# Transposed rows kept in device memory between two stages, on one core

## Chip, core and metric

The kernel runs on one core of a Trainium2 chip. The metric is the device time of one execution in microseconds; the median of the runs counts.

## The reference

Two layers are applied to x of shape (2, 2048, 256), 4096 rows in all. The change touches the first layer only:

```
xn = layernorm(x)
# branch 1: linear attention and a gated network
q, k, v = split(xn @ Wqkv + bqkv);  qp = elu(q) + 1;  kp = elu(k) + 1
kv = kp^T v (per batch);  k_sum = sum(kp)
attn = (qp kv) / (qp . k_sum + 1e-6)
x1 = layer_norm(xn + attn, g1, b1)
out1 = layer_norm(x1 + (silu(x1 Wg + bg) * (x1 Wu + bu)) Wd + bd, g2, b2)
# branch 2: a network on values rounded to four-bit numbers, blocks of 16
fp4(x) = blockwise quantise and dequantise
out2 = fp4(silu(fp4(xn) wgq^T) * (fp4(xn) wuq^T)) wdq^T
x = x + out1 + out2
```

The second layer is softmax attention with 16 heads plus a light and a routed heavy network; its stages follow in the same order in both kernels.

## The kernel before

Rows are worked on in tiles of 128, four tiles to a group (GROUP = 4, N4 = 512 rows), so there are NT = 32 tiles and NG = 8 groups. A tile's channels lie as CC = 2 blocks of 128. Two stages make up the first layer; each is a block in which every engine runs its own list of instructions, and the stage ends when all have.

**The key-value stage** (phase_kv, L116) goes over the tiles in steps, with each job some steps behind the one before it: VectorE takes statistics (step), normalises tile step - 4, TensorE transposes tile step - 5 (turn), ScalarE copies it out of PSUM into xT (copy_turn, step - 6), TensorE multiplies it by the key and value weights (project, step - 7), VectorE adds the bias (bias, step - 8), ScalarE keeps v (keep_v, step - 8) and takes exp and relu of k (exp, step - 9), VectorE joins them (finish_k, step - 10) and TensorE adds up kp^T v (sums, step - 11). Between them the weights of the second branch are rounded on VectorE and transposed on TensorE. All loads from device memory, x in 8 pieces (load_x) and the weights, are issued by SyncE (SP). Here xT holds four tiles and is overwritten tile by tile.

**The mix stage** (phase_mix, L455) goes over the groups. MIX_STEPS lists TensorE's and ScalarE's steps of a group; MIX_TURN (L434) is the body of a loop of 7 turns in which the steps marked 1 belong to the next group. The steps are:

- TX: transposes xn (128 channels each) for the query product; Q: the query product, one half of the channels each, evacuated by ScalarE with Exp and Relu
- XQ: transposes the rounded rows of tile n; F: gate and up products of branch 2, tile n // 2, half n % 2; HT: transposes the rounded product of tile n (two uses of a buffer); FD: its down product
- N: qp kv for two tiles; TY: transposes the normalised rows of branch 1; G: its gate and up products, six blocks; D: its down product for tile n

PSUM is shared out by use: pairs of banks (PAIR_USE, two pairs) for Q, F, N and G, two turning buffers (TURN_USE) for TX, TY, XQ and HT, two output banks (OUT_USE) for FD and D. Step n of a kind may start when the previous user of its buffer has been evacuated. The head of the stage (MIX_HEAD) runs the first steps of group 0, MIX_LAST the last group without a next one.

VectorE has its own order (turn, L840): for group i, F's products are gated (gate_f, L751) and rounded (round_h, L758); G's are gated (gate_g); FD's and D's outputs are added (add_f, add_d); between them, for the next group, norm_x (L728) writes xn, round_x (L735) rounds it in two halves, q_elu (L744) joins Q's two evacuations, attend (L767) divides by the denominator. In the order of that list round_x(0) follows round_h(3) and add_f(2); then come gate_g(4), gate_g(5), add_f(3), round_x(1), q_elu(0), q_elu(1), add_d(0) and gate_f of the next group's first half.

xn is needed by TX (transposed), by round_x and by attend. The key-value stage computes the same transposed rows as TX does.

Of the kernel before, what the change touches and what calls it, by code (L numbers as in the profile page):

```python
# [115 lines left out]
def phase_kv(nc, w, T, NT):  # L116
# [5 lines left out]
    with ExitStack() as c:  # L122
# [4 lines left out]
        WIDE = 2 * C  # L127
        amax, scale, inv = (sb(n, [P, WIDE // BLOCK]) for n in ("amax", "scale", "inv"))
        qy, qm = sb("qy", [P, WIDE]), sb("qm", [P, WIDE])
        xn, xT = sb("xn", [P, 2 * G, C]), sb("xT", [P, G, CC, P])  # L130
        kb, ek, rk, kp = (sb(n, [P, G, C]) for n in ("kb", "ek", "rk", "kp"))
        vb = sb("vb", [P, G, C + 1])
        st, ve = sb("st", [P, 2 * G, 6]), sb("ve", [P, 2, G])
# [3 lines left out]
        bank = [c.enter_context(nc.psum_tensor(f"a_wt{k}", [P, 512], F32)) for k in range(2)]  # L137
        (var_ready, pow_ready, xn_ready, turned, xT_copied, kv_ready, k_biased, v_kept, k_exp, kp_ready, kv_summed, sums_kept) = (sem(n) for n in (
            "var_ready", "pow_ready", "xn_ready", "turned", "xT_copied", "kv_ready", "k_biased", "v_kept", "k_exp", "kp_ready", "kv_summed", "sums_kept"))
        x_loaded = [sem(f"x_loaded{g}") for g in range(NG)]  # L140
        wkv_loaded, gate_loaded, up_loaded, down_loaded, bias_loaded, turn_loaded, col_loaded, loaded = (sem(n) for n in (
            "wkv_loaded", "gate_loaded", "up_loaded", "down_loaded", "bias_loaded", "turn_loaded", "col_loaded", "loaded"))
        rounded, weight_turned, weight_copied, dve_order, const_set, ident_zero, ident_set = (sem(n) for n in (
            "rounded", "weight_turned", "weight_copied", "dve_order", "const_set", "ident_zero", "ident_set"))

# [45 lines left out]
        def after(eng, event, n):  # L191

            if n > 0:
                eng.wait_ge(event, n)

        @blk.sync
        def _(sp):
            count = {}
            def by_rows(dst, src, rows, event):
                whole = rows // P  # L200
                sp.dma_start(dst[:, 0:whole, :], src[0:whole * P, :].rearrange("(m p) c -> p m c", p=P)).then_inc(event, 16)
                if rows % P:
                    sp.dma_start(dst[0:rows % P, whole, :], src[whole * P:rows, :]).then_inc(event, 16)

            def load_x(g):
                sp.dma_start(T["x"][:, g * G:(g + 1) * G, :], x_in[g * G:(g + 1) * G, :, :].rearrange("n p c -> p n c")).then_inc(x_loaded[g], 16)

            def load_row(dst, src, lo, hi, event):
                sp.dma_start(dst, src[lo:hi].partition_broadcast(P)).then_inc(event, 16)

            load_x(0)
            by_rows(T["wqkv"][:, :, C:3 * C], w["Wqkv"][:, C:3 * C], C, wkv_loaded)
            load_row(*T["rows"][0], bias_loaded)
            load_x(1)
            by_rows(nat["gate"], w["fp4_gate"], HF, gate_loaded)
            by_rows(nat["up"], w["fp4_up"], HF, up_loaded)
            load_x(2)
            by_rows(nat["down"], w["fp4_down"], C, down_loaded)
            load_x(3)
            sp.dma_start(nat["w1l"][:, :], w["w1_l"]).then_inc(turn_loaded, 16)  # L220
            by_rows(nat["w2l"], w["w2_l"], C, turn_loaded)
            by_rows(nat["w1h"], w["w1_h"], 1024, turn_loaded)
            load_x(4)
            by_rows(nat["w2h"], w["w2_h"], C, turn_loaded)
            load_x(5)
            by_rows(T["wqkv"][:, :, 0:C], w["Wqkv"][:, 0:C], C, loaded)
            by_rows(T["wg"], w["Wg"][:, 0:WHOLE], C, loaded)
            load_x(6)
            by_rows(T["wu"], w["Wu"][:, 0:WHOLE], C, loaded)
            by_rows(T["wgu"][:, :, 0:LAST], w["Wg"][:, WHOLE:WHOLE + LAST], C, loaded)  # L230
            by_rows(T["wgu"][:, :, LAST:UP_AT + LAST], w["Wu"][:, WHOLE + LAST - UP_AT:WHOLE + LAST], C, loaded)
            by_rows(T["wd"], w["Wd"], T["HG"], loaded)
            load_x(7)
            for row in T["rows"][1:]:
                load_row(*row, loaded)
            by_rows(T["wqkv1"][:, :, 0:3 * C], w["W_qkv1"], C, loaded)
            by_rows(T["wproj"], w["W_proj"], C, loaded)
            sp.wait_ge(loaded, 16 * (9 + len(T["rows"]) - 1))

        @blk.tensor  # L240
        def _(pe):
# [7 lines left out]
            def project(t):  # L249
                pe.wait_ge(xT_copied, t + 1)  # L250
                after(pe, v_kept, t - 1)
                for ch in range(CC):
                    last = pe.matmul(mm[t % 2][:, :], xT[:, t % G, ch, :], T["wqkv"][:, ch, C:3 * C], start=ch == 0, stop=ch == CC - 1)
                last.then_inc(kv_ready, 1)

            def sums(t):
# [31 lines left out]
        def _(act):  # L288
# [9 lines left out]

            def copy_turn(t):
                act.wait_ge(turned, t + 1)  # L300
                after(act, kv_ready, t - G + 1)
                act.copy(xT[:, t % G, :, :], tp[t % 2][:, :, :]).then_inc(xT_copied, 1)

            def keep_v(t):
                act.wait_ge(k_biased, t + 1)
# [23 lines left out]
            for step in range(NT + KV_LAST_LAG):  # L329
                if 0 <= step - 6 < NT:  # L330
                    copy_turn(step - 6)
                if 0 <= step - 8 < NT:
                    keep_v(step - 8)
                if 0 <= step - 9 < NT:
                    exp(step - 9)
                for n in unit_at[step]:
                    copy_weights(n)
# [14 lines left out]
        def _(dve):  # L352
# [4 lines left out]

            def stats(t):
                if t % G == 0:
                    dve.wait_ge(x_loaded[t // G], 16)  # L360
                    dve.wait_ge(o.sem, o.n)
                dve.bn_stats(st[:, t % (2 * G), :], T["x"][:, t, :]).then_inc(o.sem, o.one())

# [61 lines left out]


WHOLE, LAST, UP_AT = 640, 42, 64
MIX_HEAD = [("TX", 0), ("TX", 1), ("XQ", 0), ("Q", 0), ("Q", 1), ("F", 0), ("F", 1), ("XQ", 1), ("N", 0), ("N", 1), ("HT", 0)]
MIX_BODY = [("F", 2), ("FD", 0), ("F", 3), ("TY", 0), ("XQ", 2), ("TY", 1), ("F", 4), ("G", 0), ("G", 1), ("HT", 1), ("F", 5), ("FD", 1), ("XQ", 3),
            ("G", 2), ("G", 3), ("F", 6), ("HT", 2), ("F", 7), ("FD", 2), ("G", 4), ("G", 5), ("HT", 3)]  # L430
MIX_TAIL = [("FD", 3), ("D", 0), ("D", 1), ("D", 2), ("D", 3)]
MIX_STEPS = MIX_HEAD + MIX_BODY + MIX_TAIL

MIX_TURN = [(k, n, 0) for k, n in MIX_BODY] + [  # L434
    ("TX", 0, 1), ("TX", 1, 1), ("FD", 3, 0), ("XQ", 0, 1), ("Q", 0, 1), ("Q", 1, 1), ("D", 0, 0), ("F", 0, 1), ("D", 1, 0), ("F", 1, 1), ("XQ", 1, 1),
    ("D", 2, 0), ("N", 0, 1), ("D", 3, 0), ("N", 1, 1), ("HT", 0, 1)]
MIX_LAST = [(k, n, 0) for k, n, ahead in MIX_TURN if not ahead]
PAIR_USE, OUT_USE, TURN_USE = {}, {}, {}
for _kind, _n in MIX_STEPS:
# [3 lines left out]
        PAIR_USE[_kind, _n] = len(PAIR_USE)  # L443
    if _kind in ("FD", "D"):
        OUT_USE[_kind, _n] = len(OUT_USE)
    if _kind in ("TX", "TY", "XQ"):
        TURN_USE[_kind, _n] = len(TURN_USE)
    if _kind == "HT":
        TURN_USE["H", _n, 0] = len(TURN_USE)
# [5 lines left out]
def phase_mix(nc, T, NG):  # L455
# [5 lines left out]
    with ExitStack() as c:  # L461
# [20 lines left out]
                     var_ready0=1, var_ready1=1, rstd_ready0=1, rstd_ready1=1, z_ready0=GROUP, z_ready1=GROUP, x1b_ready=GROUP, hT_ready=6, hq_ready=GROUP,  # L482
                     f_added=GROUP, y2_ready=GROUP, x_ready=GROUP)
        S = {n: Uses(sem("m_" + n), k) for n, k in names.items()}
        dve_order, pool_order = sem("m_dve_order"), sem("m_pool_order")
        blk = c.enter_context(nc.Block())

        def pair_of(*use):
            n = PAIR_USE[use]
# [3 lines left out]
        def _(pe):  # L493
# [19 lines left out]
                pe.wait_ge(S["turn_copied"].sem, S["turn_copied"].now(i, TURN_USE[use] + 1))  # L513

            def step(kind, n, i):
                if kind == "TX":
                    b = turn_for(i, kind, n)
                    for t in range(GROUP):
                        if n == 0:
                            pe.wait_ge(S["xn_ready"].sem, S["xn_ready"].now(i, t + 1))  # L520
                        last = pe.transpose(b[:, t, :], xn[:, t, n * P:(n + 1) * P], T["ident"][:, :])
                    last.then_inc(S["turned"].sem, 1)
                elif kind == "TY":
                    b = turn_for(i, kind, n)
                    for t in range(GROUP):
                        if n == 0:
# [2 lines left out]
                    last.then_inc(S["turned"].sem, 1)  # L529
                elif kind == "Q":  # L530
                    b = pair_for(i, kind, n)
                    for ch in range(CC):
                        copied(i, "TX", ch)
                        last = pe.matmul(b[0][:, :], T["wqkv"][:, ch, n * P:(n + 1) * P], xT[:, ch, :], start=ch == 0, stop=ch == CC - 1)
                    last.then_inc(S["pair_ready"].sem, 1)
                elif kind == "XQ":
# [67 lines left out]
        def _(act):  # L604
# [4 lines left out]
                return act.copy(dst, tp[n % 2][0:rows, 0:k, :])  # L609

            def step(kind, n, i):
                if kind == "TX":

                    act.wait_ge(S["pair_ready"].sem, S["pair_ready"].before(i, PAIR_USE["Q", 1] + 1))
                    copy_turn(i, xT[:, n, :].rearrange("p (a b) -> p a b", b=P), (kind, n)).then_inc(S["turn_copied"].sem, 1)
                elif kind == "TY":
# [104 lines left out]
        def _(dve):  # L721
# [5 lines left out]

            def norm_x(i, group):  # L728
                for t in range(GROUP):
                    dve.wait_ge(S["turned"].sem, S["turned"].before(i, TURN_USE["TX", 1] + 1))  # L730
                    dve.tensor_scalar(xn[:, t, :], flat(T["x"][:, bass.ds(group * GROUP + t, 1), :]), T["mv"][:, bass.ds(group * GROUP + t, 1), 0],
                                      T["rstd"][:, bass.ds(group * GROUP + t, 1)],
                                      ALU.subtract, ALU.mult).then_inc(S["xn_ready"].sem, 1)
# [1260 lines left out]
def build_program(nc, a, out):  # L1994
# [9 lines left out]
    with ExitStack() as ctx:  # L2004
# [15 lines left out]
        with ExitStack() as c0:  # L2020
# [12 lines left out]
                         (T["bvc"], a['L1_attn_b_qkv'], 2 * C, C), (T["b1h"], a['L1_ffn_b1_h'], 0, 1024)]  # L2033
            T["consts"] = [(T["minus_half"][:, :], -0.5)]
            sb(c0, "kv", [P, 2, CC, C + 1]); sb(c0, "mv", [P, NT, 2]); sb(c0, "rstd", [P, NT])
            phase_kv(nc, w, T, NT)
            phase_mix(nc, T, NG)
        T["qkT"] = nc.dram_tensor("qk_parts", [2, 2, QK_PARTS, C, S_], BF16, kind="Internal").ap()
# [34 lines left out]
```

## Time and profile before

| what | value |
|---|---|
| median of 3 runs | 2117.89 us (2117.14 to 2124.28) |
| the profiled execution | 2123.53 us, span 2121.8 us |
| TensorE matmuls (PE) | busy 1977.0 us, 93% |
| TensorE weight loads (PEld) | 846.8 us, 40%, beside the matmuls |
| VectorE (DVE) | 934.9 us, 44% |
| ScalarE (ACT) | 1399.5 us, 66% |
| GpSimd (POOL) | 289.2 us, 14% |
| key-value stage | 0 to about 134 us |
| mix stage | about 134 to 796 us |
| device memory over the span | 34 GB/s |

Shares are means over the whole span; the stages have different limits. A matmul row's time runs from its start to a modelled end, so two in a row overlap a little, and the distance from start to start is the better price. A transpose on TensorE is listed as a MATMUL with t_ident.

### The profile page before, as it was taken

To read this page: it belongs to the slowest core of one execution; us is meant where nothing else is said; L and a number is where in the kernel's file an instruction comes from. 1 tells how busy PE (TensorE), PEld (TensorE's weight loads), DVE (VectorE), ACT (ScalarE), POOL (GpSimd) and SP (SyncE) were. 2 spreads that over 40 slices of the span, in tenths; PEclk is the share of its full clock that TensorE was granted. 3 is DMA by queue.
4 is the path that set the end of the run, shared out by engine and by line. 5 is a ranking of instruction groups with operands and counts; after the bars stand their busy time and mean duration, and the time that the engine had idled before them with its cause. 6 is when DMAs were issued, how large, how long until landed. Compare 5 with 4: busy or idle time off the path is not lost. (4 is left out here: it accounts for less than half of the span.)

```text
span 2121.8 us, 31684 instructions
## 1 busy us (share of the span) xinstructions
PE 1977.0 (93%) x10095; PEld 846.8 (40%) x10095; DVE 934.9 (44%) x2376; ACT 1399.5 (66%) x1944; POOL 289.2 (14%) x321
## 2 busy tenths in 40 slices
PE   6889999999999977886999999999999999999998
PEld 3545665665665644553222222222222222222237
DVE  7857878878878857785123330230000000000003
ACT  2433333333333313777899999999999999999962
POOL 1002303303303313555000000001000000000000
PEclk9999999999999998898999999999999999999999
DMA  9000000000000001234100100101101101101005
GB/s 276 1 1 1 1 0 0 0 0 0 0 0 0 0 1 38 100 125 157 34 25 22 31 22 25 31 16 51 31 15 30 30 15 30 30 15 30 16 0 169
DMA packets 60362, 72.58 MB, mean 34 GB/s; under 512 B 13422, under 2 KB 51864, under 8 KB 60280
## 3 DMA queue, kind: packets, MB, share of 16 engines
q1 hardware_dynamic: 55608, 69.93, 10.9%
q0 software_dynamic: 576, 1.57, 0.2%
q10 hardware_dynamic: 4096, 0.02, 0.2%
q8 instruction: 47, 0.77, 0.2%
q14 instruction: 35, 0.29, 0.0%
HBM read 45.40 MB, written 26.08 MB: 34 GB/s over the span
## 5 line engine op out<-in xcount | busy, mean ns | idle before, releaser
L1500 ACT ACTIVATE s_e<-s_sc 128x1024 f32<-128x1024 f32 (+1 forms) x1056 | 979.9, 1003 | 46.9 <-PE s_sc L1531 39.6
L1544 PE MATMUL s_ob<-s_e,s_v 128*32 128x512 f32 x4096 | 546.9, 606 | 0.1
L1655 DVE COPY s_o<-s_ob 128x512 f32<-128x512 f32 x32 | 22.1, 692 | 665.6 <-PE s_ob L1544 665.6
L1531 PE MATMUL s_sc<-t_q,t_k 99*128 99x512 bf16 x1024 | 270.7, 384 | 13.1 <-DMA t_q<-softmax_shift 11.2
L1531 PE MATMUL s_sc<-s_q,s_k 99*128 99x512 bf16 x1024 | 271.0, 381 | 0.0
L1531 PEld LDWEIGHTS s_sc<-t_q,t_k 99*128 99x128 bf16 x1024 | 80.0, 98 | 263.2 <-ACT s_e L1500 188.6
L1531 PEld LDWEIGHTS s_sc<-s_q,s_k 99*128 99x128 bf16 x1024 | 78.4, 97 | 258.4 <-ACT s_e L1500 202.9
L1544 PEld LDWEIGHTS s_ob<-s_e,s_v 128*32 128x32 f32 x4096 | 80.7, 108 | 218.4 <-ACT s_e L1500 130.7
L662 ACT ACTIVATE m_th<-m_mm,t_bg 128x512 f32<-128x512 f32 (+1 forms) x48 | 33.0, 687 | 129.2 <-PE m_mm L586 125.6
L652 ACT ACTIVATE m_tf<-m_mm 128x352 f32<-128x352 f32 x64 | 29.7, 463 | 128.1 <-PE m_mm L548 128.0
L572 PE MATMUL m_out<-t_wdq,m_hqT 128*128 128x256 f32 (+1 forms) x384 | 94.4, 387 | 1.2 <-ACT m_hqT L609 1.2
L592 PE MATMUL m_out<-t_wd,m_hT 128*128 128x256 f32 (+1 forms) x384 | 94.5, 388 | 0.0
L548 PE MATMUL m_mm<-t_wgq,m_xqT 128*128 128x352 f32 x256 | 90.3, 475 | 3.9 <-DVEq L781 3.9
L548 PE MATMUL m_mm<-t_wuq,m_xqT 128*128 128x352 f32 x256 | 86.2, 459 | 0.0
L572 PEld LDWEIGHTS m_out<-t_wdq,m_hqT 128*128 128x128 f32 (+1 forms) x384 | 69.6, 189 | 23.8 <-issue 12.1
L592 PEld LDWEIGHTS m_out<-t_wd,m_hT 128*128 128x128 f32 (+1 forms) x384 | 69.3, 189 | 23.8 <-issue 15.3
L756 DVE TENSOR_TENSOR m_hf<-m_tf,m_uf 128x352 f32<-128x352 f32 x64 | 44.4, 703 | 73.3 <-ACT m_uf L653 70.2
L586 PE MATMUL m_mm<-m_x1T,t_wg 128*128 128x512 f32 x160 | 76.0, 597 | 0.0
L586 PE MATMUL m_mm<-m_x1T,t_wu 128*128 128x512 f32 x160 | 75.2, 592 | 0.0
L609 ACT COPY m_hqT<-m_tp 128x512 f32<-128x512 f32 x64 | 24.3, 435 | 74.3 <-PE m_tp L566 74.1
L1906 POOL DMA_INDIRECT x_rows<-o_routed,t_slot_row x4 | 4.1, 1018 | 470.7 <-DVE o_routed L1974 470.7
L1006 PE MATMUL p_qk<-t_wqkv,p_xT 128*128 128x512 f32 x128 | 68.0, 658 | 0.0
(305 smaller groups left out, 2596.3 us busy)
## 6 DMA issues: line engine op xcount, KB each, us to landing
qk_parts<-p_partsT SPq DMA_DIRECT2D x48, 256.0 KB, 3.1
t_q<-qk_parts SPq DMA_DIRECT2D x96, 64.0 KB
t_k<-qk_parts SPq DMA_DIRECT2D x96, 64.0 KB
s_q<-qk_parts SPq DMA_DIRECT2D x96, 64.0 KB
s_k<-qk_parts SPq DMA_DIRECT2D x96, 64.0 KB
t_x<-in_L_attn_x SPq DMA_DIRECT2D x8, 512.0 KB, 9.4
xn_rows<-p_xn SPq DMA_DIRECT2D x8, 512.0 KB, 3.8
x_rows<-t_x SPq DMA_DIRECT2D x8, 512.0 KB, 2.9
```

Of the source, the lines that this page charges most:

```text
L548: last = pe.matmul(b[j][:, 0:HALF], xqT[:, t % 2, ch, :], wt[:, ch, half * HALF:(half + 1) * HALF], start=ch == 0, stop=ch == CC - 1)
L572: last = pe.matmul(b[:, 0:C], hqT[0:rows, m, :], T["wdq"][0:rows, m, :], start=m == 0, stop=m == len(FB) - 1)
L586: last = pe.matmul(b[j][0:rows, :], wt[:, ch, r0:r0 + rows], x1T[:, ch, :], start=ch == 0, stop=ch == CC - 1)
L592: last = pe.matmul(b[:, 0:C], hT[0:rows, m, n * P:(n + 1) * P], T["wd"][0:rows, m, :], start=m == 0, stop=m == len(GB) - 1)
L609: return act.copy(dst, tp[n % 2][0:rows, 0:k, :])
L652: act.activation(tf[:, half, :], pair[pk][0][:, 0:HALF], ACT.Silu)
L662: act.activation(th[0:rows, n % 2, :], pair[pk][0][0:rows, :], ACT.Silu, bias=T["bg"][0:rows, n:n + 1])
L756: dve.tensor_tensor(hf[:, half * HALF:(half + 1) * HALF], tf[:, half, :], uf[:, half, :], ALU.mult).then_inc(S["f_gated"].sem, 1)
L1006: last = pe.matmul(qkb[t % 2][:, :], xT[:, t % G, ch, :], T["wqkv1"][:, ch, 0:2 * C], start=ch == 0, stop=ch == CC - 1)
L1500: act.activation(ex_of(s)[:, 0:n], sc[s % BANKS_][:, 0:n], ACT.Exp, scale=D ** -0.5).then_inc(S["exp_done"].sem, 1)
L1531: last = pe.matmul(sc[s % BANKS_][:, j * 512:(j + 1) * 512], ks[h][:, kt * P:(kt + 1) * P], qs[h][:, qc * 512:(qc + 1) * 512], start=True, ...
L1544: last = pe.matmul(ob[h][32 * qc:32 * qc + 32, :], vh[h][:, kt, :], ex_of(s)[:, j * 512:(j + 1) * 512], start=kt == 0, stop=kt == KT - 1)
```

## The change

The key-value stage keeps its transposed rows: xT becomes two buffers of a group each (twice the room), and when a group's four tiles are copied, ScalarE issues a store of 512 KB to a new tensor xT_rows in device memory. In the mix stage SyncE, which had nothing to do there, loads group i's transposed rows into xT, as soon as Q of the group before has read it. The steps TX on TensorE and ScalarE are gone, and so are their uses of the turning buffers and VectorE's wait for them. In the loop, Q0 of the next group moves from behind XQ0 to directly behind HT3, ahead of FD3. In load_x eight semaphores become four, with a wait for the load four pieces earlier.

```diff
-        xn, xT = sb("xn", [P, 2 * G, C]), sb("xT", [P, G, CC, P])
+        xn, xT = sb("xn", [P, 2 * G, C]), sb("xT", [P, 2, CC, N4])
...
             def load_x(g):
-                sp.dma_start(T["x"][:, g * G:(g + 1) * G, :], x_in[g * G:(g + 1) * G, :, :].rearrange("n p c -> p n c")).then_inc(x_loaded[g], 16)
+                after(sp, x_loaded[g % 4], g // 4 * 16)
+                sp.dma_start(T["x"][:, g * G:(g + 1) * G, :], x_in[g * G:(g + 1) * G, :, :].rearrange("n p c -> p n c")).then_inc(x_loaded[g % 4], 16)
...
             sp.wait_ge(loaded, 16 * (9 + len(T["rows"]) - 1))
+            for k in range(2):
+                sp.wait_ge(xT_out[k], NG // 2 * 16)
...
             def copy_turn(t):
                 act.wait_ge(turned, t + 1)
-                after(act, kv_ready, t - G + 1)
-                act.copy(xT[:, t % G, :, :], tp[t % 2][:, :, :]).then_inc(xT_copied, 1)
+                g = t // G
+                after(act, kv_ready, t - 2 * G + 1)
+                if g >= 2 and t % G == 0:
+                    act.wait_ge(xT_out[g % 2], g // 2 * 16)
+                act.copy(xT[:, g % 2, :, t % G * P:(t % G + 1) * P], tp[t % 2][:, :, :]).then_inc(xT_copied, 1)
+
+            def store_turned(g):
+                act.wait_ge(xT_copied, G * (g + 1))
+                act.dma_start(T["xT_rows"][g, :, :], xT[:, g % 2, :, :].rearrange("p c n -> p (c n)")).then_inc(xT_out[g % 2], 16)
...
                     keep_v(step - 8)
+                if 0 <= step - 9 < NT and (step - 9) % G == 0:
+                    store_turned((step - 9) // G)
                 if 0 <= step - 9 < NT:
                     exp(step - 9)
...
-MIX_HEAD = [("TX", 0), ("TX", 1), ("XQ", 0), ("Q", 0), ("Q", 1), ("F", 0), ("F", 1), ("XQ", 1), ("N", 0), ("N", 1), ("HT", 0)]
+MIX_HEAD = [("XQ", 0), ("Q", 0), ("Q", 1), ("F", 0), ("F", 1), ("XQ", 1), ("N", 0), ("N", 1), ("HT", 0)]
...
 MIX_TURN = [(k, n, 0) for k, n in MIX_BODY] + [
-    ("TX", 0, 1), ("TX", 1, 1), ("FD", 3, 0), ("XQ", 0, 1), ("Q", 0, 1), ("Q", 1, 1), ("D", 0, 0), ("F", 0, 1), ("D", 1, 0), ("F", 1, 1), ("XQ", 1, 1),
+    ("Q", 0, 1), ("FD", 3, 0), ("XQ", 0, 1), ("Q", 1, 1), ("D", 0, 0), ("F", 0, 1), ("D", 1, 0), ("F", 1, 1), ("XQ", 1, 1),
...
+        @blk.sync
+        def _(sp):
+            for i in range(NG):
+                if i:
+                    sp.wait_ge(S["pair_ready"].sem, S["pair_ready"].now(i - 1, PAIR_USE["Q", 1] + 1))
+                    sp.wait_ge(xT_loaded, i * 16)
+                sp.dma_start(xT[:, :, :].rearrange("p c n -> p (c n)"), T["xT_rows"][i, :, :]).then_inc(xT_loaded, 16)
...
                 elif kind == "Q":
                     b = pair_for(i, kind, n)
+                    pe.wait_ge(xT_loaded, (i + 1) * 16)
                     for ch in range(CC):
-                        copied(i, "TX", ch)
...
                 for t in range(GROUP):
-                    dve.wait_ge(S["turned"].sem, S["turned"].before(i, TURN_USE["TX", 1] + 1))
                     dve.tensor_scalar(xn[:, t, :], flat(T["x"][:, bass.ds(group * GROUP + t, 1), :]), T["mv"][:, bass.ds(group * GROUP + t, 1), 0],
```

## Rows read from the trace of the kernel before

**Rows 1.** The page: its first line.

```profile
span 2121.8 us, 31684 instructions
```

**Rows 2.** Windows: busy time by engine, clock, DMA, over one loop turn.

```profile
216.00:295.00 79.00, 74.67 (x276) 46.45 (x276) 63.63 (x126) 26.35 (x54) 20.40 (x22) 1.00 0.00 0
```

**Rows 3.** Waits of TensorE, mix stage: us in total, times, longest.

```profile
PE m_tp L521 <- ACT m_hqT L609: 7.9, 7, 1.1
PE m_tp L540 <- DVE m_xq L83: 6.9, 8, 4.5
```

**Rows 4.** Timeline, TensorE, one turn: start, duration, instruction, idle before.

```profile
448.26 0.87 PE L566 MATMUL m_tp<-t_ident,m_hq 128*128 128x128 f32 x6
450.27 1.13 PE L521 MATMUL m_tp<-t_ident,m_xn 128*128 128x128 f32 x8 [1.13 <-ACT m_hqT L609]
451.24 2.95 PE L572 MATMUL m_out<-t_wdq,m_hqT 128*128 128x256 f32 x12
454.50 0.43 PE L540 MATMUL m_tp<-t_ident,m_xq 128*128 128x128 f32 x2 [0.31 <-DVE m_xq L83]
454.77 3.66 PE L534 MATMUL m_mm<-m_xT,t_wqkv 128*128 128x512 f32 x8
458.26 2.95 PE L592 MATMUL m_out<-t_wd,m_hT 128*128 128x256 f32 x12
```

**Rows 5.** Timeline, ScalarE, the same turn.

```profile
447.10 0.68 ACT L667 ACTIVATE m_tu<-m_mm,t_bu 128x512 f32<-128x512 f32 x1
...
449.53 0.76 ACT L609 COPY m_hqT<-m_tp 128x512 f32<-128x512 f32 x2
450.17 0.27 ACT L638 COPY m_hqT<-m_tp 64x128 f32<-64x128 f32 x1
...
456.81 1.28 ACT L644 ACT_TABLE_LOAD   x1 [1.47 <-PE m_mm L534]
458.11 0.69 ACT L644 ACTIVATE m_eq<-m_mm,t_bq 128x512 f32<-128x512 f32 x1
```

**Rows 6.** Timeline, VectorE, the same turn.

```profile
440.94 0.53 DVE L756 TENSOR_TENSOR m_hf<-m_tf,m_uf 128x352 f32<-128x352 f32 x1 [2.50 <-ACT m_uf L653]
...
453.67 0.69 DVE L83 TENSOR_TENSOR m_xq<-m_qy,m_xscale 128x512 f32<-128x512 f32 x1
...
462.90 0.42 DVE L823 TENSOR_TENSOR m_y<-m_out,m_z 128x256 f32<-128x256 f32 x1
...
466.00 0.53 DVE L756 TENSOR_TENSOR m_hf<-m_tf,m_uf 128x352 f32<-128x352 f32 x1 [2.02 <-ACT m_uf L653]
```

**Rows 7.** Head of the mix stage: timelines of TensorE and GpSimd, one window.

```profile
142.20 0.69 PE L540 MATMUL m_tp<-t_ident,m_xq 128*128 128x128 f32 x2 [4.47 <-DVE m_xq L83]
142.68 6.25 PE L534 MATMUL m_mm<-m_xT,t_wqkv 128*128 128x512 f32 x8
...
134.32 0.72 POOL L689 TENSOR_TENSOR t_bd<-t_bd,t_b 128x256 f32<-128x256 f32 x1 [26.91 <-SPq L461]
...
136.00:142.00 6.00, 1.65 (x8) 0.94 (x8) 5.69 (x13) 1.07 (x2) 0.00 (x0) 0.65 0.00 0
```

**Rows 8.** Key-value stage timelines; DMA issues (ns min/median/max); landing times (page).

```profile
22.04 0.37 ACT L307 COPY a_vb<-a_mm 128x256 f32<-128x256 f32 x1 [1.95 <-DVE a_kb L382]
...
107.99 0.37 ACT L307 COPY a_vb<-a_mm 128x256 f32<-128x256 f32 x1 [1.32 <-DVE a_kb L382]
...
26.73 0.41 DVE L387 SCALAR_TENSOR_TENSOR a_kp<-a_ek,a_rk 128x256 f32<-128x256 f32 x1
...
L206 SPq DMA_DIRECT2D t_x<-in_L_attn_x x8: 434/564/4612, 0.8 to 32.1; - x8
L960 SPq DMA_DIRECT2D x_rows<-t_x x8: 359/366/382, 859.8 to 1001.1; - x8
...
t_x<-in_L_attn_x SPq DMA_DIRECT2D x8, 512.0 KB, 9.4
xn_rows<-p_xn SPq DMA_DIRECT2D x8, 512.0 KB, 3.8
```

More of the change, by code:

```diff
@@ L139, in phase_kv @@
             "var_ready", "pow_ready", "xn_ready", "turned", "xT_copied", "kv_ready", "k_biased", "v_kept", "k_exp", "kp_ready", "kv_summed", "sums_kept"))
-        x_loaded = [sem(f"x_loaded{g}") for g in range(NG)]
+        x_loaded = [sem(f"x_loaded{g}") for g in range(4)]
         wkv_loaded, gate_loaded, up_loaded, down_loaded, bias_loaded, turn_loaded, col_loaded, loaded = (sem(n) for n in (
             "wkv_loaded", "gate_loaded", "up_loaded", "down_loaded", "bias_loaded", "turn_loaded", "col_loaded", "loaded"))
+        xT_out = [sem(f"xT_out{k}") for k in range(2)]
         rounded, weight_turned, weight_copied, dve_order, const_set, ident_zero, ident_set = (sem(n) for n in (
@@ L252, in project @@
                 for ch in range(CC):
-                    last = pe.matmul(mm[t % 2][:, :], xT[:, t % G, ch, :], T["wqkv"][:, ch, C:3 * C], start=ch == 0, stop=ch == CC - 1)
+                    last = pe.matmul(mm[t % 2][:, :], xT[:, t // G % 2, ch, t % G * P:(t % G + 1) * P], T["wqkv"][:, ch, C:3 * C], start=ch == 0, stop=ch == CC - 1)
                 last.then_inc(kv_ready, 1)
@@ L359, in stats @@
                 if t % G == 0:
-                    dve.wait_ge(x_loaded[t // G], 16)
+                    dve.wait_ge(x_loaded[t // G % 4], t // G // 4 * 16 + 16)
                     dve.wait_ge(o.sem, o.n)
@@ L445 @@
         OUT_USE[_kind, _n] = len(OUT_USE)
-    if _kind in ("TX", "TY", "XQ"):
+    if _kind in ("TY", "XQ"):
         TURN_USE[_kind, _n] = len(TURN_USE)
@@ L484, in phase_mix @@
         S = {n: Uses(sem("m_" + n), k) for n, k in names.items()}
-        dve_order, pool_order = sem("m_dve_order"), sem("m_pool_order")
+        dve_order, pool_order, xT_loaded = sem("m_dve_order"), sem("m_pool_order"), sem("m_xT_loaded")
         blk = c.enter_context(nc.Block())
+        @blk.sync
[5 more added lines that the diff above has]
+                sp.dma_start(xT[:, :, :].rearrange("p c n -> p (c n)"), T["xT_rows"][i, :, :]).then_inc(xT_loaded, 16)
         def pair_of(*use):
@@ L515, in step @@
             def step(kind, n, i):
[L516 to L523, printed above, removed]
+                if kind == "TY":
                     b = turn_for(i, kind, n)
@@ L611, in step @@
             def step(kind, n, i):
[L612 to L616, printed above, removed]
+                if kind == "TY":
                     act.wait_ge(S["pair_ready"].sem, S["pair_ready"].before(i, PAIR_USE["G", 5] + 1))
@@ L2035, in build_program @@
             sb(c0, "kv", [P, 2, CC, C + 1]); sb(c0, "mv", [P, NT, 2]); sb(c0, "rstd", [P, NT])
+            T["xT_rows"] = nc.dram_tensor("xT_rows", [NG, P, CC * N4], F32, kind="Internal").ap()
             phase_kv(nc, w, T, NT)
```

## The prediction

> **What bounds the kernel now.** I read the share of busy time first, then each stage's windows, then TensorE's waits, and last the three engines' timelines over one turn of the first layer's loop. The profiled execution has a span of 2121.8 us [rows 1]. The change touches two stages of it: the key-value stage (0 to about 134 us) and the mix stage (about 134 to 796 us). Everything behind them runs as before.
>
> In a full turn of the mix loop TensorE is busy 74.67 of 79.00 us, VectorE 63.63, ScalarE 26.35, at a full granted clock (2.4 GHz) [rows 2]. So TensorE sets the pace, and its idle 4.33 us say where it stands still. Two of those stops lie in the part that the change rewrites: the eight transposes of TX wait for ScalarE's copy of HT3, 7.9 us in 7 stops, the longest 1.1; and XQ waits for VectorE's rounding of the next group, 6.9 us in 8 stops, of which one of 4.5 belongs to the first group [rows 3]. That leaves about (6.9 - 4.5) / 7 = 0.34 us a turn. The seven stops of TX, one for each group read ahead, are nearly equal, so one turn stands for seven.
>
> In that turn [rows 4] TensorE does: HT3 at 448.26, ending at 449.13; a stop to 450.27; TX (eight transposes) to 451.24, where FD3 starts; a stop of 0.31; XQ0 at 454.50; Q0 and Q1 from 454.77; D0 at 458.26.
>
> **The change, part by part.**
>
> **TX goes.** TX itself takes 451.24 - 450.27 = 0.97 us and has 1.13 to 1.14 of standstill before it [rows 4]: 2.1 us a turn that a count of removed work would book as gain, and with the 0.31 before XQ0 2.4 us, or 7 x 2.4 = 17 us over the loop. That is the upper bound, not my sum, because XQ0 does not wait for TensorE. It waits for the rounded rows, whose last operation on VectorE runs from 453.67 to 454.36 [rows 6], and VectorE works almost without a stop from 440.94 (when F7's output reaches it) over the rounding for HT3 and round_x to there. Nothing in that chain uses TX. So counted from F7, XQ0 stays at 454.50 whatever TensorE saves before it.
>
> **Q0 is moved ahead of FD3 and XQ0.** This is where the gain comes from. Q0 and Q1 together take 458.26 - 454.77 = 3.49 us from start to start, one of them 1.745 us [rows 4]. The new order is HT3, Q0, FD3, XQ0, Q1, D0. Worked out with the old durations: Q0 from about 449.0 to 450.7; FD3 takes 2.9 and ends at about 453.6; XQ0 waits some 0.9 for VectorE and starts at 454.50 as before; Q1 at 454.77; D0 at 454.77 + 1.745 = 456.51 in place of 458.26. Gain: 1.745 us a turn.
>
> Does Q0 stand where it can run? It needs a free pair of banks; ScalarE frees that pair with the second evacuation of G4, 447.10 to 447.78 [rows 5], over a microsecond ahead. FD3 needs HT3's copies: they run from 449.53 to 450.44 [rows 5], where TX stood still for them; Q0 now covers them. For Q0 ScalarE has a table load of 1.28 us and two evacuations of 0.69 [rows 5], from about 450.9 to 453.6; XQ0's copy can't begin before XQ0 itself at 454.50, so it is not delayed.
>
> Is the gain kept behind D0? VectorE finishes round_x and qpT at 462.90 and turns to add_d(0), whose input is long there [rows 6]. This point does not move, as it hangs on F7. The next operation, gate_f(0) at 466.00, comes after 2.02 us of standstill for ScalarE's evacuation of F0 [rows 6]; moved forward by 1.745 it still has 0.27 left. From there on all (F1, round_h, N, D, HT0, the variances) follows F0 and moves with it. The margin is thin, so I keep 0 to 0.3 us a turn of loss in the range. HT3 and F2 to F7 hang on the same chain and move as a whole. The last turn has nothing ahead and gains nothing: 7 x 1.745 = 12.2 us.
>
> **The first group.** TX runs once more at the head of the stage, inside the wait for round_x: XQ0 starts at 142.20 after 4.47 us of standstill, and Q0, Q1 at 142.68 take 6.25 us where they take 3.66 in the loop [rows 7, 4]. So nothing is gained there. Its xT must be loaded: SP can issue when the stage's first operation runs, 134.32 [rows 7], and Q0 needs it at 142.68, 8.4 us later. The old kernel's loads of the same 512 KB land in 9.4 us while eight of them and the weights compete, its stores of 512 KB in 3.8 [rows 8]. Alone, the load should be near the latter; bounds 0 and +1.0 us, I take 0. The seven later loads have a whole turn and are free.
>
> On the clock: the granted clock fell to 0.65 on average between 136 and 142 us although TX ran in it [rows 7], and Q's 6.25 us is the price of the half clock (1.2 GHz). With TX gone the standstill is one piece. If the clock rose later by TX's own 1.65 us it would cost half of that, 0.8 us; below, nothing can be gained from it. I take 0. The Trainium skill (TensorE: Matmul & The Clock Gate, "PE-mode transpose") says that a transpose does not count as busy in the way a matmul does; by it the loss is 0, by plain counting 0.8 us.
>
> **The key-value stage** gains eight stores of 512 KB, each issued by ScalarE between keep_v and exp, plus a wait for its own copies, which are done by then. Queued behind such an issue are exp, relu, a weight copy and the next xT copy; VectorE's finish_k waits for exp in the next step. The nearest rows: an issue of 512 KB takes SP 0.36 to 0.38 us as a store in quiet, and 0.43 to 4.61 (median 0.56) as a load while the weights stream in [rows 8]. ScalarE stands still for 1.32 us ahead of keep_v even in the tightest steps [rows 8]. The store of group 0 follows keep_v of tile 1 at 22.04, and finish_k(0) reads exp at 26.73 [rows 8]: 22.41 + 0.56 + 0.73 = 23.7, or at the worst 4.61 of issue 27.8, which is 1.0 late. Only stores 0 and 1 fall into the stream of loads. Value 0; bounds 0 and 4.6 + 4.6 - 2 x 1.32 = 6.6. The added wait ahead of the copy of tile 8 looks at a store issued five steps earlier, where one step is some 26.73 - 22.04 = 4.7 us; with 3.8 to 9.4 us to land [rows 8] it costs nothing. The last store is issued with two more tiles' evacuations and the last four tiles' sums still ahead of the stage's end, and costs nothing either. The waits of SP before loads 4 to 7 look at loads issued four earlier.
>
> **Sum.** 2121.8 - 12.2 = 2109.6 us of span. The profiled execution took 2123.53, 1.7 more than its span, so 2111.3 for one like it. It lies 5.6 us above the median of the runs, 2117.89; on the scale of the median the forecast is 2117.89 - 12.2 = 2105.7, a gain of 0.58%. (About 0.5%, 10.6 us, is what a measurement of this kernel tells from no change.)
>
> **The rivals.**
>
> **A. TensorE alone counts.** If VectorE's chain came forward too (its norm_x loses a wait), the whole 2.4 us a turn would be had: 2117.89 - 17 = 2101 us. Against it: the rows show VectorE, not the removed wait, busy ahead of XQ0 [rows 6]. Chance 0.07.
>
> **B. The slack behind is less than 1.745.** F0's gate has 0.27 us over; if semaphore latencies or the dearer order on ScalarE (Exp for Q0, then XQ0's copy, then Exp for Q1) take 0.3 to 0.8 us a turn, the gain is 7 x 0.95 to 7 x 1.45, 6.6 to 10.1 us: 2107.8 to 2111.3. For it: the thin margin. Chance 0.16.
>
> **C. Slow issue under load.** Stores 0 and 1 hold ScalarE as long as SP's slowest load, 6.6 us in all: 2112.3. For it: the row of 4.61. Against: one in eight only, on a queue with many loads before it. Chance 0.08.
> The Trainium skill (DMA: Bandwidth & Descriptors, "Issuing engines are not separate DMA queues") says that transfers from any issuing engine run interleaved on the same 16 engines, and the second queue saves only issue time. As a mechanism here: each of the two early stores could put the loads behind it 3.8 us later [rows 8], and if VectorE awaited one of them each time, 7.6 us would be lost, 2113.3. No load is awaited after the first microseconds. Chance 0.03.
>
> **D. Slower: the store holds ScalarE in every step where it stands.** Its place is the key-value stage, its price 8 x (h - 1.32) for a hold of h us. Break-even with the loop's gain is h = 1.32 + 12.2 / 8 = 2.85 us; at h = 4.61 it loses 26.3 and the kernel takes 2117.89 - 12.2 + 26.3 = 2132.0. For it: 4.61 has been seen. Against: stores of this size took SP 0.37 [rows 8]. Chance 0.04.
>
> **E. It does nothing**: Q0 does not run ahead, as it waits for its pair, or the time comes back at HT1 or HT3. 2118. Chance 0.05.
>
> **How the numbers follow.** The forecast has the remaining chance, 0.57, with its own range 2104 to 2108. The range for 8 in 10 reaches over B and C: 2102.5 to 2112.5; A, D, E and the interleaved loads, 0.19, stay out. Faster by over 0.5% means under 2107.3: A, nearly all of the forecast's case and a little of B, 0.62. Within 0.5%: the rest of B, C, E and the slow edge of the forecast, 0.33. Slower by over 0.5%: D and mishaps, 0.05.
>
> **What would show it.** Right: a turn of 77.2 to 77.4 us where it is 78.9 to 79.0 now; TX's line gone; XQ0's wait for VectorE grown from 0.3 to about 0.9 us; Q0 directly behind HT3; ScalarE's evacuation wait at gate_f(0) shrunk from 2.02 to about 0.3; the key-value stage as long as before; issues of ScalarE's stores under 1 us. Wrong: a new wait at Q0, FD3 or F0, a first group longer than before, VectorE's finish_k waiting for exp, or a turn whose waits behind D0 have grown by what was saved ahead of it.

## The result, and the profile after

The changed kernel takes 2109.89 us (median of 6 runs, 2108.62 to 2111.29), the kernel before 2118.48 in the same comparison (6 runs, 2117.14 to 2124.28). The ratio is 0.9955, with a 95% interval from 0.9942 to 0.9968: faster, by about 0.45%, which is clear of no change but under the 0.5% that the prediction thought the likelier. In a second comparison (5 runs against 9) the same file gave 0.9945 (0.9932 to 0.9959). The ratios and their intervals are worked out from all runs of both sides and need not be the quotient of the two medians. The forecast was 2105.7 us within 2102.5 to 2112.5, or 0.9942 as a ratio.

The first line of the page, and the two transfers of the change in its list of DMA issues (KB each, us from issue to landing):

```profile
span 2107.8 us, 31494 instructions
...
xT_rows<-a_xT ACTq DMA_DIRECT2D x8, 512.0 KB, 2.6
m_xT<-xT_rows SPq DMA_DIRECT2D x8, 512.0 KB, 3.2
```

The same turn as in [rows 4], TensorE's timeline (HT is now L580, Q L548, FD L586, XQ L554, D L606):

```profile
442.98 0.87 PE L580 MATMUL m_tp<-t_ident,m_hq 128*128 128x128 f32 x6
443.69 1.88 PE L548 MATMUL m_mm<-m_xT,t_wqkv 128*128 128x512 f32 x4
445.41 2.95 PE L586 MATMUL m_out<-t_wdq,m_hqT 128*128 128x256 f32 x12
449.13 0.44 PE L554 MATMUL m_tp<-t_ident,m_xq 128*128 128x128 f32 x2 [0.78 <-DVE m_xq L83]
449.40 1.88 PE L548 MATMUL m_mm<-m_xT,t_wqkv 128*128 128x512 f32 x4
451.12 2.95 PE L606 MATMUL m_out<-t_wd,m_hT 128*128 128x256 f32 x12
```

From HT3 to D0 it takes 451.12 - 442.98 = 8.14 us from start to start, where [rows 4] have 458.26 - 448.26 = 10.00. This distance is the yardstick for what follows. Q0 stands directly behind HT3 without a wait; FD3 follows without a wait; XQ0 still waits for VectorE, now 0.78 us in place of 0.31. VectorE's timeline of that turn answers to [rows 6]:

```profile
435.65 0.53 DVE L765 TENSOR_TENSOR m_hf<-m_tf,m_uf 128x352 f32<-128x352 f32 x1 [2.50 <-ACT m_uf L663]
...
448.38 0.69 DVE L83 TENSOR_TENSOR m_xq<-m_qy,m_xscale 128x512 f32<-128x512 f32 x1
...
449.60 0.74 DVE L814 SCALAR_TENSOR_TENSOR m_hT<-m_tu,t_bu,m_th 42x512 f32<-42x512 f32 x1
...
458.87 0.53 DVE L765 TENSOR_TENSOR m_hf<-m_tf,m_uf 128x352 f32<-128x352 f32 x1 [0.18 <-ACT m_uf L663]
...
462.94 0.53 DVE L765 TENSOR_TENSOR m_hf<-m_tf,m_uf 128x352 f32<-128x352 f32 x1 [2.39 <-ACT m_uf L663]
```

The chain from the gate of F7 to the rounded rows takes 448.38 - 435.65 = 12.73 us; in [rows 6] it is 453.67 - 440.94 = 12.73. VectorE did not come forward by a hundredth, so what TensorE saved ahead of XQ0 could only become waiting or make room. The gate of F0 has 0.18 us of standstill left of its 2.02, that of F1 2.39.

Windows from one HT3 to the next, before and after (length, then busy time and instructions of PE, PEld, DVE, ACT, POOL, then clock, DMA share, GB/s):

```profile
368.96:448.26 79.30, 74.99 (x276) 46.58 (x276) 63.88 (x127) 26.35 (x55) 20.68 (x22) 1.00 0.00 0
```

```profile
365.39:442.98 77.59, 73.86 (x269) 45.72 (x269) 63.98 (x127) 25.41 (x53) 20.70 (x22) 1.00 0.02 7
```

A turn is 1.71 us shorter; TensorE's busy time fell by 1.13 and its standstill by 0.58.

The head of the stage, against [rows 7]:

```profile
142.04 0.69 PE L554 MATMUL m_tp<-t_ident,m_xq 128*128 128x128 f32 x2 [9.77 <-DVE m_xq L83]
142.53 6.10 PE L548 MATMUL m_mm<-m_xT,t_wqkv 128*128 128x512 f32 x8
...
142.00:148.00 6.00, 5.96 (x9) 2.70 (x10) 5.43 (x11) 1.64 (x3) 0.00 (x0) 0.54 0.00 1
```

TX is gone and the standstill is one of 9.77 us. Q takes 6.10 us where it took 6.25. The granted clock was 0.54 on average from 142 to 148 us (the third number from the end), where the kernel before had 0.50, so the half clock (1.2 GHz) lasted no longer than before.

### The profile page after: what moved, and what is told of

The parts are those of the page before. It is cut to its first block and busy times, and to the rows that moved or that the text cites. A ratio compares the mean times of both kernels' runs of the same rounds, so it can differ in the third digit from the quotient of the medians.

```text
span 2107.8 us, 31494 instructions
## 1 busy us (share of the span) xinstructions
PE 1965.3 (93%) x10031; PEld 840.3 (40%) x10031; DVE 935.0 (44%) x2376; ACT 1393.1 (66%) x1928; POOL 289.5 (14%) x321
## 5 line engine op out<-in xcount | busy, mean ns | idle before, releaser
L586 PE MATMUL m_out<-t_wdq,m_hqT 128*128 128x256 f32 (+1 forms) x384 | 94.4, 387 | 1.2 <-ACT m_hqT L623 1.2
L606 PE MATMUL m_out<-t_wd,m_hT 128*128 128x256 f32 (+1 forms) x384 | 94.5, 388 | 0.0
L586 PEld LDWEIGHTS m_out<-t_wdq,m_hqT 128*128 128x128 f32 (+1 forms) x384 | 70.1, 189 | 27.1 <-issue 13.8
L606 PEld LDWEIGHTS m_out<-t_wd,m_hT 128*128 128x128 f32 (+1 forms) x384 | 69.3, 189 | 23.8 <-issue 15.3
```

What stands on the lines that cost most here:

```text
L586: last = pe.matmul(b[:, 0:C], hqT[0:rows, m, :], T["wdq"][0:rows, m, :], start=m == 0, stop=m == len(FB) - 1)
L606: last = pe.matmul(b[:, 0:C], hT[0:rows, m, n * P:(n + 1) * P], T["wd"][0:rows, m, :], start=m == 0, stop=m == len(GB) - 1)
```

## The stages of every kernel

Four times are read from each profile: the first operation of the mix stage (GpSimd), the first statistics of the next stage, the first and the last exponential of the attention (starts of both). "Mix", "project" and "attend" are the lengths between them in us; HT3 to D0 is that of the fourth turn. Ratios are to the kernel before on the same chip.

| kernel | HT3 to D0 | mix | project | attend | ratio (95%) |
|---|---|---|---|---|---|
| before | 10.00 | 663.7 | 215.9 | 1027.1 | |
| changed | 8.14 | 651.6 | 214.4 | 1026.8 | 0.9955 (0.9942 to 0.9968) |
| e1 before, again | 10.00 | 663.2 | 213.8 | 1024.8 | 0.9994 (0.9985 to 1.0003) |
| e2 TX gone, Q0 not moved | 9.88 | 663.9 | 213.8 | 1024.9 | 0.9991 (0.9980 to 1.0001) |
| e3 Q0 moved, TX kept | 9.58 | 660.2 | 215.1 | 1027.1 | 0.9977 (0.9967 to 0.9988) |
| e4 stores only | 10.00 | 663.7 | 215.9 | 1027.1 | 0.9998 (0.9989 to 1.0008) |
| f1 changed, again | 8.15 | 651.9 | 214.4 | 1026.9 | 0.9945 (0.9932 to 0.9959) |
| f2 Q1 ahead too | 7.41 | 647.3 | 215.4 | 1026.9 | 0.9920 (0.9907 to 0.9934) |
| f3 and the head's Q | 7.41 | 643.8 | 213.8 | 1024.8 | 0.9891 (0.9876 to 0.9907) |
| f4 stores in four parts | 8.16 | 651.5 | 215.1 | 1027.1 | 0.9943 (0.9930 to 0.9957) |
| g1 add_f(2) later | 7.83 | 649.7 | 213.7 | 1024.8 | 0.9925 (0.9911 to 0.9938) |
| g2 f3 and add_f(2) later | 7.83 | 646.7 | 214.1 | 1024.9 | 0.9913 (0.9899 to 0.9928) |

The mix stage of one file repeats within 0.5 us; the stages behind it, whose instructions are the same in every kernel, do not. Each file has one profile (the kernel before and the changed kernel two), but for an effect of a few us the length of the mix stage still says more than the ratio, whose interval is some 5 us wide.

## The experiments

**e1, the kernel before unchanged.**

> The kernel before, unchanged, to learn which of its stages differ from one profiled execution to the next. The mix stage grew shorter by 12.2 us between the two profiles (798.0 to 785.8 at the first statistics of the next stage, 0.2 of it in the key-value stage), the whole span by 14.0, but the medians by only 8.6. Theory 1 (the profile of before was a long one): this profile's mix stage is as long as before (first statistics of the next stage at 797.5 to 798.5) and a later stage is shorter by several us than in the first profile, ratio 1.000. Theory 2 (the mix stage itself is shorter in ordinary executions than in the first profile): first statistics of the next stage at 793 to 795.

Measured: mix 663.2 us, as before, the next stage beginning at 797.2 (a little under the 797.5 named); project 2.1 and attend 2.3 us shorter, span 2116.6 against 2121.8. Theory 1 holds. The first profile of before had both later stages long. The change of the mix stage is 663.2 to 663.7 against 651.6 to 651.9: 11.3 to 12.1 us.

**e2, TX gone, nothing moved.**

> The changed kernel, but Q0 of the next group stands where it stood, behind XQ0: TX is gone, nothing is moved. Theory (XQ0 hangs on VectorE, so removed work ahead of it becomes waiting): no gain, 2118 us, ratio 0.999 to 1.001, XQ0 waits some 1.3 us a turn and D0 comes as late after F7 as before. Rival (removed work of TensorE counts, Q0's place does not matter): 7 x 1.7 to 2.1 us, 2103 to 2106 us, ratio 0.994.

The edit against the changed kernel:

```diff
-    ("Q", 0, 1), ("FD", 3, 0), ("XQ", 0, 1), ("Q", 1, 1),
+    ("FD", 3, 0), ("XQ", 0, 1), ("Q", 0, 1), ("Q", 1, 1),
```

TensorE's waits in the mix stage (us in total, times, longest):

```profile
PE m_tp L554 <- DVE m_xq L83: 18.3, 8, 9.8
PE m_out L586 <- ACT m_hqT L623: 8.5, 8, 1.2
```

No gain: ratio 0.9991 (its interval, 0.9980 to 1.0001, would allow 4 us), and a mix stage of 663.9 us, none shorter than before. The removed work stands in these two lines: FD3 waits for ScalarE's copies of HT3 (about 1.0 us a turn; TX used to wait there), and XQ0 for VectorE ((18.3 - 9.8) / 7 = 1.2 us a turn; 1.3 was expected). Rival A, with 2101 us, and the count of removed work fall with it. This kernel also has all eight stores and all eight loads, and its mix stage takes 663.9 us against 663.2 to 663.7 before, so they cost next to nothing there.

**e3, Q0 moved behind FD3, TX kept.**

> The kernel before with TX kept; only Q0 is moved, from behind XQ0 to behind FD3 (behind HT3 it could not stand, as it needs TX's copies). Theory: XQ0 starts when TensorE comes to it, about 455.9 in the turn of the rows, and D0 at about 457.9 in place of 458.26: 7 x 0.3 to 0.4 = 2.1 to 2.8 us, about 2116 us, ratio 0.999. Rival (the order alone makes the gain): 12 us, 2106 us, ratio 0.994.

```diff
-    ("TX", 0, 1), ("TX", 1, 1), ("FD", 3, 0), ("XQ", 0, 1), ("Q", 0, 1), ("Q", 1, 1),
+    ("TX", 0, 1), ("TX", 1, 1), ("FD", 3, 0), ("Q", 0, 1), ("XQ", 0, 1), ("Q", 1, 1),
```

Measured: 10.00 - 9.58 = 0.42 us a turn, mix 660.2 (3.0 to 3.5 less), ratio 0.9977. A little more than the theory's 2.1 to 2.8 us, far from the rival's 12. So of two halves neither makes the gain by itself: without TX gone Q0 has no room, without Q0 moved the room is spent waiting.

**e4, the stores alone.**

> The key-value stage of the changed kernel with its eight stores, the mix stage of the kernel before (TX kept, the stored rows are not read). Theory: the stores cost nothing, key-value stage over at 134.3 us, 2118 us, ratio 0.999 to 1.001. Rival (the stores cost the 3 us that the medians lack against the 12.2 us of the loop): 2121 us, ratio 1.0015.

Ratio 0.9998, mix as before, its first operation at 134.82 against 134.32 [rows 7] and 134.02 (e1) without stores; in the changed kernel, with the same stores, it is 134.17. Over all profiles but f4's the mix stage begins at 133.91 to 135.15 with the stores (eight profiles) and at 133.97 to 134.32 without (three), so a cost of some tenths of a us can't be told from the scatter, and 3 us can be excluded. The issue on ScalarE is short even while the weights stream in. From the changed kernel (ns min/median/max, first and last start, then landing in us):

```profile
L313 ACTq DMA_DIRECT2D xT_rows<-a_xT x8: 326/326/354, 21.9 to 123.6; - x8
...
DMA to landing us min/median/max: 2.6/2.6/7.1
```

**f4, each store in four parts**, 32 issues.

> The changed kernel with each store cut into four DMAs of 128 KB, so 32 issues on ScalarE in place of 8. Theory (an issue of 0.33 us lies in ScalarE's idle time of 1.3 us and more a step): 4 x 0.33 = 1.3 us a group still fits, the key-value stage ends within 0.3 us of 134.2, ratio to the changed kernel 1.000. Rival (a longer hold of ScalarE delays exp and through it finish_k and the sums): 1 us for each group, 5 to 8 us more, key-value stage over at 139 to 142.

```diff
-                act.dma_start(T["xT_rows"][g, :, :], xT[:, g % 2, :, :].rearrange("p c n -> p (c n)")).then_inc(xT_out[g % 2], 16)
+                for part in range(4):
+                    act.dma_start(T["xT_rows"][g, :, part * 256:(part + 1) * 256],
+                                  xT[:, g % 2, :, :].rearrange("p c n -> p (c n)")[:, part * 256:(part + 1) * 256]).then_inc(xT_out[g % 2], 16)
```

```profile
L314 ACTq DMA_DIRECT2D xT_rows<-a_xT x32: 326/456/481, 21.8 to 126.2; - x32
```

The hold of ScalarE grows from 0.33 to four times 0.46, 1.8 us a group, and the mix stage begins at 135.43; in the profiles with eight stores it begins between 133.9 and 135.2, so the stage ends at least 0.3 and at most 1.5 us later (0.3 was expected at most), in one profile. The ratio, 0.9943, is not to be told from that of the changed kernel beside it, 0.9945. The rival's 5 to 8 us are excluded.

**f1, the changed kernel again.**

> The changed kernel, unchanged, beside many runs of the kernel before on the same chip. Theory (the gain is the 12.2 us of the mix stage, and the smaller difference of the first medians came from later stages, whose length varied by up to 4 us between profiles of one kernel): ratio 0.9935 to 0.9955, the mix stage again 651 to 652 us long against 663 to 664. Rival (3 us are lost somewhere in ordinary executions): ratio 0.9955 to 0.9965.

Ratio 0.9945, mix 651.9. The theory's range and the stage lengths fit; the interval (0.9932 to 0.9959) reaches just into the rival's.

**f2, Q1 ahead of XQ0 as well.**

> The changed kernel with Q1 of the next group too put ahead of XQ0: HT3, Q0, FD3, Q1, XQ0, D0. Theory (XQ0's wait of 0.78 us for VectorE is filled by Q1, and what follows hangs on F1, whose gate on VectorE has 2.39 us of slack, not on F0's, which has 0.18): 0.8 us a turn, 7 x 0.8 = 5.5 us less than the changed kernel, mix stage 646 us, XQ0 without a wait. Rival (the margin of 0.18 us at F0's gate binds): 7 x 0.2 = 1.3 us less, and the wait moves to the gate of F.

```diff
-    ("Q", 0, 1), ("FD", 3, 0), ("XQ", 0, 1), ("Q", 1, 1),
+    ("Q", 0, 1), ("FD", 3, 0), ("Q", 1, 1), ("XQ", 0, 1),
```

TensorE and VectorE in the same turn:

```profile
447.16 1.98 PE L548 MATMUL m_mm<-m_xT,t_wqkv 128*128 128x512 f32 x4
448.98 0.38 PE L554 MATMUL m_tp<-t_ident,m_xq 128*128 128x128 f32 x2
449.27 3.05 PE L606 MATMUL m_out<-t_wd,m_hT 128*128 128x256 f32 x12
...
457.69 0.52 DVE L765 TENSOR_TENSOR m_hf<-m_tf,m_uf 128x352 f32<-128x352 f32 x1
...
461.19 0.52 DVE L765 TENSOR_TENSOR m_hf<-m_tf,m_uf 128x352 f32<-128x352 f32 x1 [1.98 <-ACT m_uf L663]
```

XQ0 has no wait, the gate of F0 none either (it is now late by VectorE's own queue), and F1's still has 1.98 us. HT3 to D0 is 7.41, 0.73 less than in the changed kernel; mix 651.9 - 647.3 = 4.6 us less (5.5 was named), ratio 0.9920. The theory holds, and the rival's 1.3 us is exceeded, at 0.66 us a turn where 0.8 was named.

**f3, at the head too.**

> As the kernel before this one, and at the head of the mix stage Q0 and Q1 of group 0 too ahead of XQ0, so that they run in the 9.8 us in which TensorE waits for VectorE. The load of the stored rows lands about 137.4 (issue 133.84, 3.2 us to land). Theory: F0 starts at 143 to 144 in place of 148.5, F1's gate 1 to 5 us earlier (the clock of F0 and F1, half or full, decides), so 1 to 5 us less than with Q1 ahead alone, likeliest 4; mix stage 642 us. Rival (VectorE's chain round_x, q_elu sets the head anyway): under 1 us.

```diff
-MIX_HEAD = [("XQ", 0), ("Q", 0), ("Q", 1),
+MIX_HEAD = [("Q", 0), ("Q", 1), ("XQ", 0),
```

```profile
138.10 5.79 PE L548 MATMUL m_mm<-m_xT,t_wqkv 128*128 128x512 f32 x8 [4.84 <-DMA m_xT<-xT_rows]
143.72 0.38 PE L554 MATMUL m_tp<-t_ident,m_xq 128*128 128x128 f32 x2
145.50 1.45 PE L562 MATMUL m_mm<-t_wgq,m_xqT 128*128 128x352 f32 x4 [1.40 <-ACT m_xqT L623]
...
142.00:148.00 6.00, 4.60 (x15) 2.31 (x14) 5.66 (x12) 3.96 (x6) 0.00 (x0) 0.97 0.28 89
```

Q runs as soon as the load has landed and pays for the half clock in what was standstill; XQ0 and F run at the full clock (granted 0.97 on average from 142 to 148 us, 0.54 in the changed kernel). F starts at 145.50 in place of 148.47. It is not the 143 to 144 that was named, as ScalarE copies XQ0 only behind Q's evacuations, for which F waits 1.40 us. Mix 643.8 against 647.3: 3.5 us, where 4 was named. 2098.17 us, ratio 0.9891: the best kernel of the study, 1.1% under the one before.

**g1, VectorE does add_f(2) behind round_x(0).**

> The changed kernel in which VectorE does add_f(2) behind round_x(0) of the next group, not ahead of it; TensorE's order is that of the changed kernel. Theory (XQ0 waits for VectorE's chain and for nothing else): the rounded rows come 0.8 us earlier, XQ0's wait of 0.78 us falls to under 0.1, and with F1's gate still 2 us and more free of VectorE the turn is 0.7 to 0.8 us shorter: 5 us less than the changed kernel, mix stage 646 to 647 us, ratio to the kernel before 0.992. Rival (XQ0 hangs on something else, such as ScalarE's copies or the turning buffer, or VectorE's load as a whole sets the turn): no gain, mix stage 651 to 652 us, ratio 0.9945.

```diff
-                add_f(i, 2)
                 if more:
                     round_x(ahead, 0)
+                add_f(i, 2)
```

```profile
447.08 0.44 PE L554 MATMUL m_tp<-t_ident,m_xq 128*128 128x128 f32 x2
447.35 1.88 PE L548 MATMUL m_mm<-m_xT,t_wqkv 128*128 128x512 f32 x4
449.58 2.84 PE L606 MATMUL m_out<-t_wd,m_hT 128*128 128x256 f32 x11 [0.35 <-DVE m_hT L814]
...
446.33 0.69 DVE L83 TENSOR_TENSOR m_xq<-m_qy,m_xscale 128x512 f32<-128x512 f32 x1
446.94 0.42 DVE L822 TENSOR_TENSOR m_mixed<-m_out,t_x 128x256 f32<-128x256 f32 x1
447.74 1.13 DVE L816 TENSOR_TENSOR m_hT<-m_tu,m_th 128x512 f32<-128x512 f32 x1 [0.39 <-DVE m_mixed L822]
...
447.59 0.73 POOL L713 TENSOR_TENSOR m_mixed<-m_mixed,t_b 128x256 f32<-128x256 f32 x1 [19.91 <-DVEq L825]
```

XQ0's wait is gone, as the theory said, and it hung on VectorE alone. But the gain is 651.9 - 649.7 = 2.2 us in the mix stage, not 5: D0 now waits 0.35 us for the gates of G, which the moved addition pushes back. (D0 had 0.78 us there in the changed kernel: 449.60 + 0.74 = 450.34 against 451.12.) Since the same release lets GpSimd add its bias to mixed at that moment, the first of these gates also takes 1.13 us in place of 0.68. Most of the new wait seems to come from that: without the 0.45 us that the gate was longer, the two gates would have ended at 449.08, before TensorE came to D0 at 449.23 (an estimate from these rows; GpSimd's addition was not moved to try it). The rival falls, the theory's number was too high by the next wait in line.

**g2, both.**

> The kernel with Q1 and the head's Q0 and Q1 ahead of XQ0, and VectorE's add_f(2) behind round_x(0) as well. Theory: XQ0 has no wait left in the loop there, so the earlier rows buy nothing, mix stage 643 to 644.5 us, ratio to the kernel before 0.989. Rival (VectorE's order is worth 5 us wherever it is made): mix stage 639 us, ratio 0.9865.

```profile
446.16 0.38 PE L554 MATMUL m_tp<-t_ident,m_xq 128*128 128x128 f32 x2
446.86 3.05 PE L606 MATMUL m_out<-t_wd,m_hT 128*128 128x256 f32 x12 [0.32 <-DVE m_hT L814]
```

Neither: mix 646.7, 2.9 us longer than f3, ratio 0.9913. Where XQ0 has no wait left, the move brings nothing and only its price is seen. HT3 to D0 is 7.83 in place of f3's 7.41, and 7 x 0.42 = 2.9 us; 0.32 of the 0.42 stands in the line above as D0's wait. The theory had the earlier rows right and left this price out, though g1 has it too.

## Where the prediction was right and where wrong

- **XQ0 hangs on VectorE.** Right: the chain is 12.73 us before and after, and e2 and g1 show it from both sides. Removing TX alone is worth nothing.
- **Q0's 1.745 us a turn is the gain.** Right in mechanism; measured 1.71 from HT3 to HT3. HT3 to D0 shrank by 1.86; 0.15 of it came back behind D0, among them 0.11 at HT1, whose wait went from 1.15 to 1.26 us. Over the stage 11.3 to 12.1 us against 12.2.
- **Sizes that were off.** XQ0's wait was put at 0.9 and is 0.78. The gate of F0 was to keep 0.27 and keeps 0.18. The turn was given as 78.9 to 79.0 us and its successor as 77.2 to 77.4; they are 79.3 and 77.6, as I had divided the time from the first group's copy, which is shorter than a turn, by seven.
- **Key-value stage at 0.** Right for the medians (e4). The bound of 4.61 us an issue, on which rivals C and D rested, was far off: no issue took over 0.36 us in the changed kernel. The row of SP's stores, 0.37 [rows 8], was the nearer one.
- **The first load at 0.** Right: issued at 133.84, landed some 3.2 us later, wanted at 142.5.
- **The clock at the head at 0.** Right: no later rise; the eight transposes had bought nothing. Read in windows of 1 us, the granted clock leaves 0.5 between 147.5 and 148.6 us in two profiles with TX (before, e4) and in three without (changed, f1, e2). That agrees with the Trainium skill (TensorE: Matmul & The Clock Gate, "PE-mode transpose"), by which the loss was to be 0.
- **Rival B, a slack too short,** fell: 0.15 us a turn came back, under its 0.3.
- **The interleaved loads.** "Only stores 0 and 1 fall into the stream of loads" was wrong: the first three stores, at 21.9, 36.5 and 51.8 us, landed after 7.1, 6.6 and 5.6 us, the five later ones after 2.6. The loads of x landed after 10.0 to 10.1 us (median) in every profile with the stores and after 9.4 to 9.5 in the three without; the waits in load_x came with the stores in all of them, so the two were not told apart. VectorE's waits for x stayed at 2 (4.8 us in all in the changed kernel, 5.1 in the first profile of before), so nothing was lost. By the Trainium skill (DMA: Bandwidth & Descriptors, "Issuing engines are not separate DMA queues") transfers issued by different engines interleave on the same DMA engines; the longer landings agree with it.
- **The step that missed is the level.** "On the scale of the median the forecast is 2117.89 - 12.2 = 2105.7" took the median of three runs as a fixed level, and expected the whole gain between two medians. The measured 2109.89 is 4.2 us above it: 0.6 because the median of before is 2118.48 in six runs, 3.6 because only 8.6 us lie between the two first medians, and 9.7 in f1's comparison. The mix stage did lose 11.3 to 12.1. The stages behind the mix stage took 213.7 to 215.9 and 1024.8 to 1027.1 us in the twelve profiles, with no instruction of theirs changed. The changed kernel's two profiles have attend at 1026.8 and 1026.9, near its long end, e1's at 1024.8. The median of before was 2118.48, 2122.25, 2119.61 and 2122.17 us in the four comparisons. Over all its 65 runs, e1's among them, it is 2121.1, over the 11 of the changed kernel 2109.9, and between these lie 11.2 us. So the gain is nearly that of the mix stage, and the small first difference was in the main the draw of the runs of before; the rest, at most 1 us, no run explains. The chance for "faster by over 0.5%", 0.62, was too high for that reason: a gain of 0.58% lay too near the bound for a scatter that the three runs shown, 2117.14 to 2124.28, already hinted at.
- **That the range held was luck in part.** 2109.89 lies outside the forecast's own 2104 to 2108 and inside the 2107.8 to 2111.3 of rival B, whose mechanism did not occur. The range reached that far for B and C, not for the scatter of the later stages.

What stays open is why the later stages differ in length. The same stretch of the project stage has another granted clock in the first profile of before (first line) than in e1's (second line; the last three numbers are the clock, the DMA share and GB/s):

```profile
890.00:920.00 30.00, 24.46 (x112) 14.53 (x110) 24.65 (x63) 22.33 (x41) 16.92 (x19) 0.89 0.42 142
```

```profile
889.20:919.20 30.00, 23.65 (x129) 14.33 (x128) 26.21 (x67) 24.42 (x45) 17.82 (x19) 0.99 0.41 141
```

But from 798 to 1013 us the granted clock is 0.88 in both, so the clock alone is not shown to be the cause.

## What to carry to other kernels

In this kernel, work that was removed ahead of a wait for another engine was worth nothing until something was moved into its place; so ask first what the step behind it waits for, and price the change by what can be run there (Q0, 1.7 us a turn; Q1, 0.7 more; the head's Q, 3.5 once). When an operation is moved on the engine that is waited for, look at the two or three results that come behind it: g1 gained a 0.78 us wait and lost most of it at the next one. A store of 512 KB and its reload cost ScalarE 0.33 us and SyncE 0.32 us of issue here, and nothing that could be measured on the critical path. A change of half a per cent needs the lengths of the stages, or many runs: two medians of six runs differed by 8.6 us where the stage had lost 12.

## What the hardware showed that I had not expected

- GpSimd's addition beside a VectorE operation of two inputs lengthens the latter: 1.13 us for the gate at 447.74 in g1 with GpSimd busy from 447.59 to 448.32, 0.68 for the same form with GpSimd idle. In g1 the median of the 128x512 gates rose to 1.113 us from 0.692. Of those gates that stand in a timeline row of their own, the ones beside this addition take 1.11 to 1.19 us and all others 0.68 or 0.69, in g1 (9 and 3 rows) and in the kernel before too (2 and 10). The direction agrees with the Trainium skill (SBUF — State Buffer, "SBUF: two separate sides"), which describes one port pair that the two share and that one of them holds for a whole instruction. The loss, 1.13 - 0.68 = 0.45 us, is somewhat less than the 0.58 us for which the two overlap.
- ScalarE issues a store of 512 KB in 0.354 us at 21.9 us, while 314 to 382 GB/s move (windows 18 to 30 us), and in 0.326 from 66.3 us on, when the stream is over; four issues in a row take 0.46 each (median).
- At the head the full clock came back earlier when matmuls began earlier: with Q from 138.1 (f3) the granted clock is 1.00 from 143 us on, with Q from 142.5 (changed kernel) only from 148. Eight transposes at 136.1 in the kernel before brought it no earlier: there it is 0.50 to 148 us and 1.00 behind.
